# A state space block with experts: first norm from one logarithm pair, coefficient over pairs, and the state sum kept token-major

**Trace summary.** How to read it: one execution, slowest core, us unless ns; L and a number is a source line. 1 busy time by engine, 2 the same in 40 slices (tenths; PEclk the granted TensorE clock), 3 DMA queues, 4 the chain that set the end, 5 groups by cost and what they waited for, 6 DMA issues and landing times. The chain is left out here.

```text
span 2124.1 us, 23273 instructions
## 1 busy us (share of the span) xinstructions
PE 1670.8 (79%) x6186; PEld 906.4 (43%) x6186; DVE 1762.0 (83%) x4204; ACT 1541.6 (73%) x3276; POOL 1356.5 (64%) x1209
## 2 busy tenths in 40 slices
PE   4787887888898888898888879888889876854552
PEld 2333444444454445454544444454545444432332
DVE  3888989899999989998999999998989998742331
ACT  4566767688887888787888788887878765654443
POOL 0235555477777777777777677777777777666554
PEclk8898899999999999998999999999989898987776
DMA  2001111122322232322322222322223222233222
GB/s 55 0 10 50 40 50 40 40 79 78 86 73 82 77 87 72 87 77 67 87 82 82 76 82 75 85 73 74 83 75 85 80 80 79 74 90 90 79 85 70
DMA packets 79876, 150.76 MB, mean 71 GB/s; under 512 B 20584, under 2 KB 46592, under 8 KB 79680
## 3 DMA queue, kind: packets, MB, share of 16 engines
q0 software_dynamic: 49152, 134.28, 22.3%
q1 hardware_dynamic: 29344, 14.65, 2.5%
q10 hardware_dynamic: 1248, 0.34, 0.1%
HBM read 145.01 MB, written 4.19 MB: 70 GB/s over the span
## 5 line engine op out<-in xcount | busy, mean ns | idle before, releaser
L1462 POOL DMA_INDIRECT rows<-in_experts,index x1024 | 981.2, 958 | 466.1 <-issue 374.4
L1348 DVE TENSOR_TENSOR_SCAN hp<-dA,fed_ps 128x1024 f32<-128x1024 f32 x256 | 582.6, 2276 | 1.2
L779 PE MATMUL ysum<-hp,ident 128*128 128x512 f32 x1024 | 521.0, 656 | 15.8 <-DVE hp L1358 10.5
L1477 POOL TENSOR_TENSOR hp<-hp,c_row 128x1024 f32<-128x1024 f32 x112 | 264.2, 2359 | 247.9 <-ACT c_row L1039 151.0
L1261 DVE CUSTOM_DVE_ANT_0 rows<-rows,xn 128x128 f32<-128x128 f32 x1024 | 271.1, 328 | 93.9 <-DMA rows<-in_experts,index 93.9
L1022 ACT ACTIVATE dA<-delta,decay 128x511 f32<-128x511 f32 x512 | 334.8, 711 | 12.3 <-issue 6.8
L1332 DVE TENSOR_TENSOR fed_ps<-du,b_ps 128x1024 f32<-128x1024 f32 x256 | 313.2, 1224 | 33.8 <-PE b_ps L754 27.4
L779 PEld LDWEIGHTS ysum<-hp,ident 128*128 128x128 f32 x1024 | 222.3, 218 | 264.3 <-issue 225.1
L1001 ACT ACTIVATE rows<-rows,coef 128x128 f32<-128x128 f32 x1024 | 310.8, 389 | 30.0 <-DVE coef L1268 30.0
L929 ACT ACT_TABLE_LOAD x218 | 279.7, 1283 | 9.0 <-PEq L539 5.0
L712 PE MATMUL bank<-rows,ident 128*128 128x256 f32 x1024 | 246.3, 396 | 32.8 <-ACT rows L1001 32.8
(11 more groups left out here) (182 smaller groups left out, 2281.3 us busy)
## 6 DMA issues: line engine op xcount, KB each, us to landing
rows<-in_experts,index POOLq DMA_INDIRECT x1024
x_in<-in_x SPq DMA_DIRECT2D x16, 256.0 KB, 4.1
x_res<-in_x SPq DMA_DIRECT2D x16, 256.0 KB, 4.5
y<-x SPq DMA_DIRECT2D x16, 256.0 KB, 2.7
rows<-in_taps SPq DMA_DIRECT2D x1, 512.0 KB
rows<-in_wq_t SPq DMA_DIRECT2D x1, 512.0 KB, 5.3
rows<-in_in_proj_t ACTq DMA_DIRECT2D x1, 256.0 KB
rows<-in_key_t SPq DMA_DIRECT2D x1, 128.0 KB, 5.2
```

Of the source, the lines that this page charges most:

```text
L779: mm = nc.tensor.matmul(ysum[:, j, :], ident[:], hp[:, BUFFER[k], j, :], start=(k == SUM_ORDER[0]), stop=(k == SUM_ORDER[-1]))
L1348: nc.vector.tensor_tensor_scan(flat, dA[:, n % NDA, :, :].rearrange("p a b -> p (a b)"), fed_ps[:].rearrange("p a b -> p (a b)"), 0.0, ALU ...
L1462: pool.indirect_dma_start(e.rows[:, t, h, :], None, A["experts"], bass.IndirectOffsetOnAxis(ap=e.index[:, t, h:h + 1], axis=0)).then_inc(e ...
L1477: pool.tensor_tensor(state, state, c_row[:, k % NCR, :].unsqueeze(1).to_broadcast([P, NH, T]), ALU.mult).then_inc(pool_read, 1)
```

**Old kernel.**

- time, median of 3 runs: 2121.37 us (2121.17 to 2126.79)
- profiled execution, time and span: 2126.03 us, 2124.1 us
- granted TensorE clock, mean: 0.898 of full
- PE busy: 1670.8 us (79%), 6186 matmul records
- DVE busy: 1762.0 us (83%)
- ACT busy: 1541.6 us (73%)
- POOL busy: 1356.5 us (64%)
- gating multiply, first and last of 16: starts at 129.9 and 1843.7 us

**Reference program.**

```python
x = layernorm(x)                                      # the block's own RMS norm follows
xn = x * rsqrt(mean(x * x, -1) + 1e-05) * norm_w
u, res = split(xn @ in_proj_w.T, 2, axis=-1)          # 256 features each
u_c = silu(causal_conv(u) + conv_b)
...
h = exp(d_t[:, :, None] * A) * h + (d_t * u_t)[:, :, None] * B_t[:, None, :]   # 16 states, scan over 512 tokens
y_t = einsum('bdn,bn->bd', h, C_t)                    # the state sum
y = ys + u_c * Dp                                     # the skip
y = y * silu(res)                                     # the gate
out = y @ out_proj_w.T + x
...
# expert layer, per token and head: a score from the best keys, and a fetched pair of rows
coef = relu(score) * gelu(dot(x, w_down[index]))
out = sum over heads of coef * w_up[index]
```

**Change tried.**

1. The state sum is built with tokens on the partitions. Each product of 128 features by 512 tokens, twice, is transposed in eight pieces of 128x128, which accumulate in PSUM over the 16 states. The skip term and the second half of the input projection (the gate) are computed token-major too. After the gating multiply, eight transposes (`pe_back`) and a ScalarE copy (`act_back`) bring the product back to features on partitions; the output projection moves from slot 0 to 1 and waits for that copy, and so does the first sum of the next batch.
2. The first norm's second root: the square of the scale is no longer formed on VectorE and rooted again. Both scales come from logarithms of the same variance, side by side, in one ScalarE step; VectorE forms both offsets.
3. The expert coefficient: ScalarE writes Relu of the score and Gelu of the dot product into neighbouring elements, and VectorE reduces each pair with a multiplication.

The rest of the diff replaces `isinstance(i, int) and i == 0` and the like by `i == 0`, in Python that builds the same program.

```diff
...
     "pe_skip": (CORE, (58,)),
-    "pe_out": (POST, (0,)),
-    "pe_ff1": (POST, (1,)),
+    "pe_back": (POST, (0,)),
+    "pe_out": (POST, (1,)),
+    "pe_ff1": (POST, (2,)),
...
-    "act_rms_x": (PRE, (5,)),
...
+    "act_back": (POST, (0,)),
...
-    "dve_square_x": (PRE, (6,)),
...
-        ln0, rs0, m20, rr0, s20 = (sb(n, [P, NT]) for n in ("ln0", "rs0", "m20", "rr0", "s20"))
+        ln0, rs0, lnx, s20 = (sb(n, [P, NT]) for n in ("ln0", "rs0", "lnx", "s20"))
...
-                self.act = sb(f"act{n}", [P, NT, HEADS])
+                self.pair = sb(f"pair{n}", [P, NT, HEADS, 2])
...
+        by_token = ysum[:].rearrange("p j (t d) -> p (j t) d", d=DI)
...
+                nc.vector.memset(eps_x[:], EPS * EPS)
...
@@ -771,19 +772,33 @@
                         if n + 1 < NS:
                             spread_b(c, split[q], n + 1)
                         if n == 1 and later(c):
-                            pe.wait_ge(y_gated, at(c - 1, 1))
+                            pe.wait_ge(y_back_sb, at(c - 1, 1))
 
                         for k in [x for x in SUM_ORDER if SUM_AT[x] == n]:
                             pe.wait_ge(*multiplied(c, k))
-                            for j in range(NH):
-                                mm = nc.tensor.matmul(ysum[:, j, :], ident[:], hp[:, BUFFER[k], j, :],
-                                                      start=(k == SUM_ORDER[0]), stop=(k == SUM_ORDER[-1]))
+                            for t in range(NT):
+                                for j in range(NH):
+                                    opens = k == SUM_ORDER[0] and j == 0 and t % HALF == 0
+                                    mm = nc.tensor.matmul(by_token[:, t, j * P:(j + 1) * P],
+                                                          hp[:, BUFFER[k], j, t * P:(t + 1) * P], ident[:],
+                                                          start=opens, stop=(k == SUM_ORDER[-1]),
+                                                          is_transpose=True, skip_group_check=True)
                             mm.then_inc(y_sum, 1)
                     for m, r, _ in due("pe_skip", i, q, slot):
                         pe.wait_ge(silu_done, at(m, 2, 0))
+                        for t in range(NT):
+                            for j in range(NH):
+                                nc.tensor.matmul(by_token[:, t, j * P:(j + 1) * P], ucs[r][:, j, t * P:(t + 1) * P],
+                                                 w_skip[:, j, :], start=False, stop=False, skip_group_check=True)
+
+                    for m, r, _ in due("pe_back", i, q, slot):
+                        pe.wait_ge(y_gated, at(m, 1))
+                        gated = ucs[r][:, NH:2 * NH, :].rearrange("p j (t d) -> p (j t) d", d=DI)
                         for j in range(NH):
-                            nc.tensor.matmul(ysum[:, j, :], w_skip[:, j, :], ucs[r][:, j, :], start=False, stop=False)
-
+                            for t in range(NT):
+                                mm = nc.tensor.transpose(ysum[:, j, t * P:(t + 1) * P],
+                                                         gated[:, t, j * P:(j + 1) * P], ident[:])
+                        mm.then_inc(y_back, 1)
                     for m, r, k in due("pe_sim_e2", i, q, slot):
                         experts_sim(e2, 0, i, m, "pe_sim_e2", k)
                     for m, r, k in due("pe_flip_e2", i, q, slot):
@@ -805,8 +820,10 @@
                                 mm = nc.tensor.matmul(bank[0][:], w_taps[:, tap, k * P:(k + 1) * P],
                                                       xrT[:, tap:tap + T], start=(tap == 0), stop=(tap == NK - 1))
                         else:
-                            mm = nc.tensor.matmul(bank[0][:], w_res[:, (k - NH) * P:(k - NH + 1) * P],
-                                                  xrT[:, NK - 1:NK - 1 + T], start=True, stop=True)
+                            for t in range(HALF):
+                                first = NK - 1 + ((k - NH) * HALF + t) * P
+                                mm = nc.tensor.matmul(bank[0][:, t * DI:(t + 1) * DI], xrT[:, first:first + P],
+                                                      w_res[:], start=True, stop=True, skip_group_check=True)
                         mm.then_inc(conv_mm, 1)
                         fill(0, i, m, "pe_conv", k, conv_sb, 2 * NH, k)
...
                     for m, r, _ in due("pe_out", i, q, slot):
                         claim(1, i)
-                        pe.wait_ge(y_gated, at(m, 1))
+                        pe.wait_ge(y_back_sb, at(m, 1))
...
@@ -985,8 +1002,12 @@
             def experts_gelu(e, m, half):
                 tiles = slice(half * HALF, (half + 1) * HALF)
                 needs(GELU_AND_TANH)
+                act.wait_ge(e.indexed, at(m, 2, half))
+                if later(m):
+                    act.wait_ge(e.weighed, at(m - 1, 2, half))
+                nc.scalar.activation(e.pair[:, tiles, :, 1], e.score[:, tiles, :], ACT.Relu)
                 act.wait_ge(e.dotted, at(m, NT, (half + 1) * HALF - 1))
-                nc.scalar.activation(e.act[:, tiles, :], e.dot[:, tiles, :], ACT.Gelu).then_inc(e.gelu, 1)
+                nc.scalar.activation(e.pair[:, tiles, :, 0], e.dot[:, tiles, :], ACT.Gelu).then_inc(e.gelu, 1)
 
             def experts_out(e, k, dst, m, half):
...
                     for m, r, _ in due("act_rstd_x", i, q, slot):
                         needs(EXP_AND_LN)
                         act.wait_ge(p_stats, at(m, 2, 1))
-                        inverse_root(mv0[:, :, 1], ln0, rs0, p_logged, at(m, 2, 0), p_rstd)
-                    for m, r, _ in due("act_rms_x", i, q, slot):
-                        needs(EXP_AND_LN)
-                        act.wait_ge(p_square, at(m, 2, 1))
-                        inverse_root(m20[:], ln0, rr0, p_logged, at(m, 2, 1), p_rstd)
-                    if isinstance(i, int) and i == -1 and slot == TURN - 1:
+                        nc.scalar.activation(ln0[:], mv0[:, :, 1], ACT.Ln, bias=eps[:, 0:1]).then_inc(p_logged, 1)
+                        nc.scalar.activation(lnx[:], mv0[:, :, 1], ACT.Ln, bias=eps_x[:, 0:1],
+                                             scale=1.0 + EPS).then_inc(p_logged, 1)
+                        act.wait_ge(p_logged, at(m, 2, 0))
+                        nc.scalar.activation(rs0[:], ln0[:], ACT.Exp, scale=-0.5)
+                        act.wait_ge(p_logged, at(m, 2, 1))
+                        nc.scalar.activation(s20[:], lnx[:], ACT.Exp, scale=-0.5).then_inc(p_rstd, 1)
+                    if i == -1 and slot == TURN - 1:
                         needs(EXP_AND_LN)
                         act.wait_ge(first_in, 16 * FIRST)
                         nc.scalar.activation(decay[:], decay[:], ACT.Exp).then_inc(decay_made, 1)
                         act.wait_ge(decay_made, 1)
                         nc.scalar.mul(decay[:], decay[:], -1.0).then_inc(decay_made, 1)
+                    for m, r, _ in due("act_back", i, q, slot):
+                        act.wait_ge(y_back, at(m, 1))
+                        nc.scalar.activation(ucs[r][:, 0:NH, :], ysum[:], ACT.Copy).then_inc(y_back_sb, 1)
                     for m, r, _ in due("act_out", i, q, slot):
                         act.wait_ge(a_out, at(m, 1))
                         if later(m):
...
@@ -1265,9 +1291,8 @@
             def experts_weigh(e, n, half):
                 tiles = slice(half * HALF, (half + 1) * HALF)
                 dve.wait_ge(e.gelu, at(n, 2, half))
-                nc.vector.scalar_tensor_tensor(out=e.coef[:, tiles, :], in0=e.score[:, tiles, :], scalar=0.0,
-                                               in1=e.act[:, tiles, :], op0=ALU.max,
-                                               op1=ALU.mult).then_inc(e.weighed, 1)
+                nc.vector.tensor_reduce(e.coef[:, tiles, :], e.pair[:, tiles, :, :], AX_X,
+                                        ALU.mult).then_inc(e.weighed, 1)
 
             def scale_taps():
 
...
@@ -1357,11 +1382,10 @@
                         dve.wait_ge(scanned, at(c, NS, n))
                         nc.vector.tensor_tensor(state, state, c_ps[:].to_broadcast([P, NH, T]), ALU.mult).then_inc(read_out, 1)
                     for m, r, _ in due("dve_shift_x", i, q, slot):
-                        dve.wait_ge(p_rstd, at(m, 2, 1))
-                        nc.vector.tensor_tensor(s20[:], rs0[:], rr0[:], ALU.mult)
-                        dve.wait_ge(p_offset, at(m, 1))
-                        nc.vector.tensor_tensor(offx[:], off0[:], rr0[:], ALU.mult).then_inc(p_shifted, 1)
-                    if isinstance(i, int) and i == -1 and slot == TAPS_SLOT:
+                        dve.wait_ge(p_rstd, at(m, 1))
+                        negative_mean(offx, mv0, s20, p_shifted)
+                        negative_mean(off0, mv0, rs0, p_offset)
...
@@ -1406,13 +1430,6 @@
                         if later(m):
                             dve.wait_ge(p_kept, at(m - 1, 1))
```

(60 more changed lines are left out.)

**Forecast.** VectorE was taken to carry the kernel, busy 94% in the full stretch, with GpSimd the next floor. The terms summed to about 5 us a batch, times 16, 80 us: 2042 us predicted, range 2005 to 2092.

**Outcome.** The edit saved 1.4% of the run time.

The changed kernel takes 2091.9 us, median of 9 runs (2087.07 to 2104.18), beside 2124.97 us for the kernel before in the same comparison. By these medians it is 33 us faster, where 79 were forecast. The ratio is 0.9861, with a 95% interval of 0.9837 to 0.9885: 1.4% faster. The profiled execution took 2097.63 us.

The account below looks back on a forecast made before the run.

Parts of the forecast that it names:

- VectorE's own work: Coefficient multiply, 880 ns to about 0.2 us, saves 2.7 us a batch; root product and squares, 0.5 us.
- VectorE's waits for TensorE: Waits for expert scores (3.7 us a batch) and spread rows: half credited as gone, 2 to 2.5 us a batch.
- VectorE had its next feeds: Output projection starts 2.5 us later, behind the gated state's way through TensorE and ScalarE; VectorE already has its feeds.
- The strongest adverse case of the prediction: TensorE stands at new transposes and projection behind ScalarE's first decays, 3 us a batch too long: 2135 us; slower 0.06.
- TensorE's work: State sum saves 15 us a batch; less skip pieces and eight transposes back, some 12 us, mostly off the path.
- The transposes: Eight back to back on TensorE take 1.1 us, against 2.04 us a state before; eight more on the way back.
- The skip in small pieces: Skip term on TensorE in small pieces: about 1.3 us more a batch.
- GpSimd's floor of 104 us a batch: GpSimd as next floor: 84 us busy a batch plus 64 issue gaps of at least 0.3 us.
- The tail from the last gate to the end: The tail of fetches was forecast to stay.

Follow-up runs that it names:

- the three kernels in which VectorE idles over 8 us a batch: The full change (0.9861), the full change with the projection later (0.9929), and the full change with tanh first, copy and projection later (0.9891).

**Why the prediction was wrong in size.**

**The cause.** The kernel became 1.4% faster (2091.9 us, 33 us less by the medians, where 79 were forecast), and all of it comes from VectorE's two small parts: with the roots and the paired coefficient alone the kernel takes 2084.6 us, 0.9845 of before, while the token-major state sum alone takes 2125.4 us, 1.0027 of before. The state sum halved TensorE's work on it (521.0 to 271.7 us) and lost what it gave at the head of each iteration, by the order of work on ScalarE. The copy of the returned tile stood there ahead of the second stage's tanh: ScalarE waited for the transposes (43.4 us in all), the tanh came late, and TensorE, in order, stood 3 us a batch for it with the feed rows of VectorE's next states behind. With nothing but tanh and copy exchanged the kernel takes 2073.9 us, 0.9782 of before, as much as with the way back left out altogether (0.9785; the projection then reads the state token-major and computes other values).

**VectorE's own work: right in sum, and partly by luck.** I forecast 3.2 us a batch less, 2.7 for the coefficient and 0.5 for the roots; it went from 107.5 to 104.3. The coefficient's mean fell from 880 to 178 ns, 2.8 us a batch. But I took the other instructions as fixed. The two-input instructions that stay are held up more or less from kernel to kernel: the new offset of the first norm takes 1.84 us in the mean with roots and coefficient alone and 0.33 in the full change (500 to 1750 us), and VectorE's work falls by only 1.9 us a batch with those parts alone and by 2.0 in the kernel with tanh and copy exchanged. It falls by 3.2 or more only in the three kernels in which VectorE idles over 8 us a batch. The trace shows what such a wait is: in the kernel before, this product of the roots (4 elements a partition) takes 3.35 us, and ends when three two-input instructions of GpSimd in a row have ended.

```profile
1032.22 2.35 POOL L1477 TENSOR_TENSOR hp<-hp,c_row 128x1024 f32<-128x1024 f32 x1
1033.68 3.35 DVE L1361 TENSOR_TENSOR s<-rs,rr 128x4 f32<-128x4 f32 x1
1034.53 1.26 POOL L1483 TENSOR_TENSOR x_res<-x_res,ln_b 128x512 f32<-128x512 f32 x1
1035.75 1.25 POOL L1488 TENSOR_TENSOR xnb<-x,beta 128x512 f32<-128x512 f32 x1
```

GpSimd's work is no less, so it seems that some other VectorE instruction with two SBUF inputs meets it: between 500 and 1750 us the dot products' mean rose from 331 to 366 ns, 2.2 us a batch, both with roots and coefficient alone and in the full change. The Trainium skill, SBUF — State Buffer, "Who interferes with whom", says that a VectorE instruction with two SBUF inputs contends with a GpSimd instruction that reads SBUF and that a reduction never does. The trace agrees in both: no paired reduction of 64 took over 188 ns, while the two-operand form took up to 4422.

```profile
L1268 DVE SCALAR_TENSOR_TENSOR coef<-score,act x64: 150/175/4422, 242.3 to 2110.5; 128x16 f32<-128x16 f32 x64
L1294 DVE TENSOR_REDUCE coef<-pair x64: 160/178/188, 232.8 to 2082.3; 128x16 f32<-128x32 f32 x64
```

(The three numbers after the count are the shortest, the median and the longest, in ns.)

**VectorE's waits for TensorE: the step that failed.** VectorE waited about 7 us a batch, most of it for TensorE. I credited half of its waits for TensorE, 2 to 2.5 us a batch, as gone with a lighter TensorE. VectorE's idle time rose instead, from 6.8 to 8.6 us a batch. Together with the 3.2 us of work that makes a batch 1.4 us shorter where 5 were forecast: some 20 us over 15 batches, and the first gate comes 8 us earlier. There are two errors in it. First, I wrote that VectorE had its next feeds by the time the way back was through; in fact its waits for the spread rows rose from 7.8 to 22.1 us between 500 and 1750 us, and for the codes from 9.7 to 23.4. The strongest adverse case of the prediction, TensorE standing 3 us a batch behind ScalarE, was the real one in kind; I had laid it to ScalarE's decays, where it was the copy and the tanh. Second, even without the trip the lighter TensorE is worth little: without the way back VectorE idles 5.1 us a batch, against 6.1 with roots and coefficient alone, and the time is 0.9785 against 0.9845, some 13 us (the intervals, 0.9759 to 0.9811 and 0.9812 to 0.9878, only just part) where I had 32 to 40. Why it is worth so little is argued and not shown. The largest of the waits, for the expert scores, is 38.9 us between 500 and 1750 us in the kernel before. Roots and coefficient alone, with TensorE's work as it was, halve it (21.4), and so does the state sum alone (19.5); with both, and without the way back, it is 20.0. So on top of VectorE's two parts the lighter TensorE took almost nothing off it. In the changed kernel TensorE itself idles before those matmuls for VectorE's mask (37.0 us over the whole run), since both share one PSUM bank and take turns on it, so part of that wait may be such a turn.

**TensorE's work.** 12 us a batch less was forecast, and 9.7 came (98.2 to 88.5, from the busy share between 500 and 1750 us). The transposes were right: 1.06 us a state, 1.09 us for the eight on the way back. The skip in small pieces cost less than forecast, 31.9 us in all beside 30.1, where 1.3 us a batch more was forecast. What I left out is the clock. The projection's matmuls run after a stand of 3 us at a granted clock of 0.5, and take 56.0 us in place of 33.3, the residual in the same bank 29.3 in place of 17.0. Together that is 35 us, 2.2 a batch, about what is missing. Over the whole stretch of 500 to 1750 us the mean granted clock is 0.92, beside 0.93 before and 0.96 with roots and coefficient alone. The Trainium skill, TensorE: Matmul & The Clock Gate, Part 1, says too that an idle TensorE falls to 1.2 GHz. The trace agrees: the granted clock is 0.53 and then 0.50 behind the stand of 3 us.

**What did not decide.** GpSimd's floor of 104 us a batch was not reached by any kernel; the fastest took 110.9. The tail from the last gate to the end is 280 us in both profiles. The first gate came 8 us earlier (122.0 against 129.9 us), which I had not forecast. A later projection is slower than an early one even when ScalarE has its new order (0.9891 against 0.9782): VectorE then waits 21.8 us for the residual that ends the feed-forward (1.0 with the early projection), and 26.0 us for spread rows (8.5), both from 500 to 1750 us.

**What to carry to other kernels.**

When a change adds a round trip between two engines that work in order, go through what stands behind each of its waits on both engines; here an exchange of two ScalarE instructions was worth 17 us by the ratios, about as much as the lighter TensorE is worth without its trip (13 us). Before a wait for an engine is credited to less work on that engine, see whether it follows the engine's load; here 107 us less of TensorE's work in a stretch of 1250 us left the wait for the scores where it was (21.4 and 20.0 us). And time that an instruction spends held up by another engine is not its own: with the instruction gone here, the dot products took 2.2 us a batch more.

**What was not expected of the hardware.**

- Float32 transposes can be summed into PSUM over 16 states, between ordinary float32 matmuls for the skip into the same region, and the state sum's eight together keep TensorE busy 1.06 us (271.7 us over 256 states) where two matmuls of 512 columns with the identity took 2.04. A transpose leaves one record, the matmul two.
- A short stand at the wrong place cost twice: 3.1 us of idle TensorE, then 3.78 us in place of 1.98 for the four records of the projection at a granted clock of 0.50 to 0.53. Half the stand did not save the clock: with tanh and copy exchanged TensorE idled 1.67 us before one projection, and it took 3.37 us, from a granted clock of 0.61.
- A VectorE instruction on 4 elements a partition took 3.35 us while GpSimd ran three two-input instructions in a row.
